# A Mamba-2 layer with a quantized FFN on one core: the scan's output kept channel by token

## The chip, the core and the metric

The kernel runs on one core of a Trainium2 chip. Its engines are TensorE (PE in the profile; PEld are its weight loads), VectorE (DVE), ScalarE (ACT), GpSimd (POOL) and SyncE (SP), which here only issues DMAs. Each engine runs its own list of instructions in order; semaphores join the lists. The metric is the time of one execution on the device in microseconds. Before the change three runs took 2036.19, 2038.20 and 2038.89 us, median 2038.2.

## What is computed

The input x has 1024 tokens of 512 numbers. The output is x1 + LN(ffn(LN(x1))) with x1 = x + LN(mamba(LN(x))). The FFN is not touched by the change. The Mamba part, cut to what matters:

```python
proj = LN(x) @ in_proj_w.T              # gate 8192 | x 8192, B 1024, C 1024 | dt 128
hBC  = silu(causal_conv4(proj[x, B, C]))
x, Bm, Cm = ...                         # 128 heads of 64; 8 groups of 16 heads share B and C (128 states)
dt = softplus(dt + dt_bias); A = -exp(A_log)
# chunks of 128 tokens; acs = cumulative sum of A*dt inside a chunk
M       = (C @ B.T) * exp(acs_l - acs_s)   [l >= s]
Y_diag  = M @ (x * dt)
states  = B.T @ (x * dt * exp(acs_last - acs));  S(c+1) = S(c) * exp(acs_last) + states
Y_off   = (C @ S) * exp(acs)
y = Y_diag + Y_off + D * x
y = y * rsqrt(mean(y*y) + eps) * norm_w * silu(gate)
return y @ out_proj_w.T
```

Products with the weights are made in three parts, from a high and a low part of each operand (high x high, low x high, high x low), in the fp32r type. Products of the scan are in fp32, which TensorE makes in two passes (each is one record in the profile, with its own weight load).

## The kernel before

The prelude (to some 100 us) normalizes and transposes the input to xt_h and xt_l (512 x 1024, channel by token), computes dt, the cumulative sums and per-head tables, and the first projection units. A **unit** is one tile of 128 output channels of the in-projection over all 1024 tokens: 2 x 12 products of 512 columns, into two PSUM banks (`prod`); ScalarE starts the convolution from it (`tap0`), VectorE adds three taps (L699), ScalarE makes the tanh, VectorE the silu (L704).

The scan then runs over 16 **half-steps** of 8 heads (512 channels), two for each of the 8 groups; `groups` unrolls the first and the last group and loops over the other six. A half-step has 8 **slots**, one for each chunk of 128 tokens; n counts the slots from 0 to 127. In the slots 0, 1, 3, 4 and 6 a unit for the next half-step is computed as well (four tiles of x, one of B or C). So the order is written out by hand, slot by slot, the same on all engines.

On TensorE a slot (function `group` under `block.tensor`) makes: the unit, if there is one; four transposes of the last slot's gated output zg (`z_transpose`, L1001); the gate of this chunk, token by channel (`gate`, 12 products, L958); the read of the state, C @ S (`yoff`, L1067, 128x512); the new state (L1089); the eight diagonal products, one for each head, with the 128x128 mask-and-decay matrix lm as weights and 64 columns of xdt moving (L1096); the transposes of the next chunk of x (L991); C @ B.T and the transpose of B for the next chunk (L995, L996); and the output projection of the last slot, 12 products (`project_out`, L958).

VectorE multiplies lm by C.B (L882), makes z's low part from the transposed PSUM tile (L722), the gate's silu (L902), scales C @ S by exp(acs) (L909), decays and adds the state (L921, L931), adds D*x (xskip, L927) and the diagonal part (L715), applies the gate (L718) and adds the projection onto acc (L730). ScalarE makes the eight decays exp(acs_l - acs_s) (L544), the copies xtok and gb out of PSUM, the squares with their sum (L566), z's high part (L555) and the high parts of weights (L518, L532, L537). POOL makes xdec, xdt and xskip from xtok (L472, L476, L482), the causal mask (L422) and the low parts of weights (L382). SP loads weights and broadcasts the cumulative sums to all partitions (`load_abc`).

In the last half-step there are no units, and the steps of the residual and the second norm (`finish_dve`, `finish_pe`, ...) are woven into its slots.

## Time and profile before

| | |
|---|---|
| runs | 2036.19, 2038.20, 2038.89 us, median 2038.2 |
| profiled execution | span 2034.5 us from first to last instruction; the run's time is some 3.7 us more |
| TensorE busy | 1929.3 us, 95% |
| VectorE, POOL, ScalarE busy | 1530.5 us (75%), 1148.2 (56%), 1005.2 (49%) |
| mean granted TensorE clock | 0.975 |
| DMA | 145.63 MB, 20.7% of the 16 engines' time on the kernel's queue |

A record of a product on TensorE lasts longer than the distance to the next one, since products are pipelined; how long a piece of work takes there is read from start to start. The other engines work on one instruction after the other. "Idle before <-X" names the instruction whose semaphore ended the wait.

### The profile page before, as it was taken

The page shows a single profiled execution, that of the slowest core. Times are in us where ns is not written, and L with a number is a line of the kernel's source. Part 1 is how long each engine was busy: PE and PEld are TensorE (multiplying, and loading weights), DVE is VectorE, ACT ScalarE, POOL GpSimd, SP SyncE. Part 2 cuts the span into 40 slices and gives each one's busy share as a digit, 9 for nine tenths or more (in the row PEclk, how much of TensorE's full clock was granted, in tenths as well). Part 3 has the DMA queues.
Part 4 walks back from the last instruction along what each step waited for, and adds up shares of the span by engine and source line. Part 5 has one row for each costly group of instructions (what it writes and reads, how often), then busy time and mean ns, then how long its engine had stood idle before and what let it go on. Part 6 is the DMA issues. An engine that isn't in the chain of part 4 may idle for free. (4 is left out here: it accounts for less than half of the span.)

```text
span 2034.5 us, 30312 instructions
## 1 busy us (share of the span) xinstructions
PE 1929.3 (95%) x9704; PEld 1562.3 (77%) x9704; DVE 1530.5 (75%) x1847; ACT 1005.2 (49%) x2280; POOL 1148.2 (56%) x851
## 2 busy tenths in 40 slices
PE   6499999999999999999999999999999999998996
PEld 5378888888788878888788878887888788776885
DVE  7877787777687767778677757777776877796777
ACT  5355555454455545555545545554555555532431
POOL 3475647566555665665555645566557475742433
PEclk9799999999999999999999999999999999988998
DMA  2321212122122221221222112222112122201211
GB/s 102 110 100 69 86 67 83 63 76 78 46 74 71 73 83 67 79 72 68 67 78 76 60 55 73 81 73 79 67 68 81 63 92 67 89 21 42 73 46 42
DMA packets 55536, 145.63 MB, mean 72 GB/s; under 512 B 11841, under 2 KB 17089, under 8 KB 51266
## 3 DMA queue, kind: packets, MB, share of 16 engines
q1 hardware_dynamic: 55362, 143.46, 20.7%
q8 instruction: 91, 1.49, 0.3%
q14 instruction: 83, 0.68, 0.1%
HBM read 138.19 MB, written 5.25 MB: 71 GB/s over the span
## 5 line engine op out<-in xcount | busy, mean ns | idle before, releaser
L699 DVE SCALAR_TENSOR_TENSOR xch<-psum,cw,xch 128x1023 f32<-128x1023 f32 x180 | 229.7, 1276 | 240.1 <-ACT xch L522 240.0
L544 ACT ACTIVATE lm<-abc,tabs 128x128 f32<-128x128 f32 x1024 | 312.8, 388 | 42.1 <-POOL abc L422 37.3
L958 PE MATMUL psum<-xt_h,unit_wh 128*128 128x512 f32 x656 | 264.3, 403 | 39.9 <-issue 24.2
L476 POOL TENSOR_TENSOR xdt<-xtok,tabs 128x512 f32<-128x512 f32 x128 | 207.9, 1624 | 166.6 <-ACT xtok L549 166.6
L1096 PEld LDWEIGHTS psum<-xdt,lm 128*128 128x128 f32 x2048 | 249.8, 193 | 63.4 <-issue 52.3
L472 POOL TENSOR_TENSOR xdec<-xtok,tabs 128x512 f32<-128x512 f32 x112 | 149.5, 1335 | 248.5 <-ACT xtok L549 234.7
L958 PE MATMUL psum<-xt_l,unit_wh 128*128 128x512 f32 x656 | 261.5, 399 | 0.0
L958 PE MATMUL psum<-xt_h,unit_wl 128*128 128x512 f32 x656 | 260.9, 398 | 0.0
L1096 PE MATMUL psum<-xdt,lm 128*128 128x64 f32 x2048 | 244.7, 273 | 6.5 <-DVE lm L882 6.5
L882 DVE TENSOR_TENSOR lm<-lm,gb 128x1024 f32<-128x1024 f32 x128 | 187.5, 1465 | 62.0 <-ACT gb L551 41.7
L958 PE MATMUL psum<-gate_wh,xt_h 128*128 128x512 f32 x512 | 212.6, 415 | 0.7 <-ACT gb L551 0.7
L958 PE MATMUL psum<-out_wh,zt_h 128*128 128x512 f32 x512 | 212.9, 416 | 0.0
L958 PE MATMUL psum<-gate_wl,xt_h 128*128 128x512 f32 x512 | 202.5, 395 | 0.0
L958 PE MATMUL psum<-out_wl,zt_h 128*128 128x512 f32 x512 | 202.2, 395 | 0.0
L958 PE MATMUL psum<-out_wh,zt_l 128*128 128x512 f32 x512 | 202.2, 395 | 0.0
L958 PE MATMUL psum<-gate_wh,xt_l 128*128 128x512 f32 x512 | 199.8, 390 | 0.0
L522 ACT ACTIVATE xch<-psum,cw 128x1024 f32<-128x1024 f32 x64 | 77.2, 1207 | 246.5 <-PE psum L958 246.4
L382 POOL TENSOR_TENSOR out_wl<-raw,out_wh 128x512 fp32r<-128x512 f32 x64 | 95.9, 1528 | 170.5 <-ACT out_wh L537 170.5
L958 PEld LDWEIGHTS psum<-xt_h,unit_wh 128*128 128x128 f32 x656 | 127.2, 194 | 70.1 <-issue 39.1
L665 ACT ACTIVATE zg<-psum 128x512 f32<-128x512 f32 x128 | 76.4, 597 | 207.4 <-PE psum L958 207.4
L482 POOL TENSOR_TENSOR xskip<-xtok,dskip 128x512 f32<-128x512 f32 x128 | 175.6, 1372 | 0.0
L382 POOL TENSOR_TENSOR gate_wl<-raw,gate_wh 128x512 fp32r<-128x512 f32 x64 | 97.9, 1531 | 117.6 <-ACT gate_wh L532 117.6
(172 smaller groups left out, 4288.1 us busy)
## 6 DMA issues: line engine op xcount, KB each, us to landing
abc<-acs_scratch SPq DMA_DIRECT2D x128, 512.0 KB, 3.8
unit_raw<-w_unit SPq DMA_DIRECT2D x79, 256.0 KB, 2.6
raw<-w_out SPq DMA_DIRECT2D x16, 1026.0 KB, 5.0
raw<-w_gate SPq DMA_DIRECT2D x16, 1024.0 KB, 4.8
f_raw<-w_unit SPq DMA_DIRECT2D x20, 256.0 KB, 2.6
down_raw<-w_down SPq DMA_DIRECT2D x11, 256.0 KB, 2.8
acc<-x SPq DMA_DIRECT2D x2, 1024.0 KB, 6.5
tables_scratch<-xch SPq DMA_DIRECT2D x1, 2048.0 KB, 7.6
```

What stands on the lines that cost most here:

```text
L382: pool.tensor_tensor(dst, src, high.bitcast(F32), ALU.subtract).then_inc(sem[done], 1)
L472: pool.tensor_tensor(heads(xdec[:, :]), heads(xtok[:, :]), per_head(tb[:, 2, c, :]), ALU.mult).then_inc(sem["xdec"], 1)
L476: pool.tensor_tensor(heads(xdt[:, :]), heads(xtok[:, :]), per_head(tb[:, 3, c, :]), ALU.mult).then_inc(sem["xdt"], 1)
L482: pool.tensor_tensor(heads(xskip[:, :]), heads(xtok[:, :]), per_head(dskip[half][:, :]), ALU.mult).then_inc(sem["xskip"], 1)
L522: act.activation(dst, prod, ACT.Identity, bias=w[:, 4:5], scale=w[:, 3:4]).then_inc(sem[done], 1)
L544: last = act.activation(lm[c % 2][:, h, :], abc[c % 2][:, h, :], ACT.Exp, bias=tabs[half][:, 0, c, h:h + 1])
L665: act.activation(zg[:, :], p_gate, ACT.Tanh, scale=0.5).then_inc(sem["gate_tanh"], 1)
L699: dve.scalar_tensor_tensor(dst[:, j:TOK], prod[:, 0:TOK - j], w[:, 3 - j:4 - j], dst[:, j:TOK], ALU.mult, ALU.add).then_inc(sem["tap"], 1)
L882: dve.tensor_tensor(lm[c % 2][:, :, :], lm[c % 2][:, :, :], gb[:, 0, :].unsqueeze(1).to_broadcast([128, HH, CHUNK]), ALU.mult).then_inc(se ...
L958: mm = pe.matmul(dst, a, b, start=(i == 0), stop=(i == n - 1))
L1096: mm = pe.matmul(p_ydiag[:, hc], lm[c % 2][:, h, :], xdt[:, hc], start=True, stop=True)
```

## The change

The scan's output y is kept channel by token (128 channels of a pair of heads on the partitions, 4 x 128 tokens in the free dimension), in one PSUM bank `p_y`.

- The state read is made with the state as weights: four products of 128 columns (`yoff`, L1204). VectorE multiplies the bank in place by exp(acs), which now runs along the tokens and comes by DMA as `ebc` (`decay_off`, L964).
- The diagonal products add onto it: xdt of a head (64 columns) are the weights, its matrix (128 columns, in place in `abc`; lm is gone) moves. Even heads write partitions 0 to 63, odd heads 64 to 127, by `tile_position` (L1227).
- D is a scalar per partition: VectorE adds D*x from xch while it copies out of PSUM (`add_skip`, four operations of 128x128, L995). No xskip.
- The output projection takes y as it is; the z transposes are gone.
- The gate is computed channel by token, as four units for each half-step, held as silu in `sg`. There are now 18 units in a group; `jobs` says which slot makes which: in half 0 one in each slot and two in the slots 3 and 5, in half 1 one in each. Two pairs of banks take turns (`unit_pair`), the tanh is written back into the pair. The first half-step's four gate units stand in the prelude.
- C.B and the transpose of B are made once per group, in half 1 of the group before (`next_g`), and held in `gst`.
- The sum of squares is over partitions now: POOL adds squares into `ssq` (`add_squares`), two small products in the end sum them.
- SP: `load_abc` for the next slot waits for the last slot's diagonal products; `load_ebc` makes two more loads in a slot; the chunk-decay table moves into tabs.

The core of the diff, TensorE and VectorE:

```diff
-            def z_transpose(m):
-                pe.wait_ge(sem["z"], m + 1)
-                for i in range(XT):
-                    mm = pe.transpose(p_tr[:, i * 128:(i + 1) * 128], zg[:, i * 128:(i + 1) * 128], ident[:, :])
-                mm.then_inc(sem["ztr"], 1)
...
+        FULL = {0: [(0, "conv", 0, 0)], 1: [(1, "gate", 0, None)], 2: [(2, "conv", 1, 1)],
+                3: [(3, "bc", 0, 2), (4, "gate", 1, None)], 4: [(5, "conv", 2, 3)],
...
-                            pe.matmul(p_yoff, bc[:, 1, sl], state[:, :], start=True, stop=True).then_inc(sem["yoff"], 1)
+                            for i in range(XT):
+                                mm = pe.matmul(tiled(p_y)[:, i, :], state[:, i * 128:(i + 1) * 128], c_now[:, sl],
+                                               start=(i == 0), stop=(i == XT - 1), skip_group_check=True)
+                            mm.then_inc(sem["yoff"], 1)
...
-                        for h in range(HH):
-                            hc = slice(h * HEAD_P, (h + 1) * HEAD_P)
-                            mm = pe.matmul(p_ydiag[:, hc], lm[c % 2][:, h, :], xdt[:, hc], start=True, stop=True)
+                            if c > 0:
+                                pe.wait_ge(sem["yoff_e"], 7 * hs + c)
+                            for h in range(HH):
+                                mm = pe.matmul(tiled(p_y)[64 * (h % 2):64 * (h % 2) + 64, h // 2, :], xdt[:, h * HEAD_P:(h + 1) * HEAD_P],
+                                               abc[c % 2][:, h, :], start=(c == 0 and h < 2), stop=(h >= HH - 2),
+                                               tile_position=(0, 64 * (h % 2)), skip_group_check=True)
...
+                        early_out = c == 0 or len(todo) == 2 or not todo
+                        if todo:
+                            unit_first(0)
+                            if c == 0:
+                                out_before()
+                            yoff()
+                            unit_second(0)
+                        else:
+                            yoff()
+                        if len(todo) == 2:
+                            out_before()
+                            unit_first(1)
+                            unit_second(1)
+                        new_state()
+                        if not todo:
+                            finish_pe(c)
+                            out_before()
+                        ydiag()
+                        next_tokens()
+                        next_g()
+                        if not early_out:
+                            out_before()
...
+                                dve.tensor_tensor(tiled(p_y), tiled(p_y), ebc[:, :, :], ALU.mult).then_inc(sem["yoff_e"], 1)
...
+                            for i in range(XT):
+                                out_y = dve.scalar_tensor_tensor(
+                                    tiled(y[:, :])[:, i, :], xch[half][:, i, sl], dcol[:, bass.ds(hs * XT + i, 1)],
+                                    tiled(p_y)[:, i, :], ALU.mult, ALU.add)
+                            out_y.then_inc(sem["y"], 1)
```

How instructions move, first on TensorE, slot 1 of the first half-step, from the state read to C.B (names: `lm` or `abc` the matrices of the heads, `gb` or `gst` C.B and transposed B). Before:

```order
L1067 MATMUL psum<-state,bc 128x512 [waits yoff_e,s_new]
L1089 MATMUL psum<-xdec,gb 128x512 [waits s_new,xdec]
L1096 MATMUL psum<-xdt,lm 128x64 [waits y,xdt,mmat]
L1096 MATMUL psum<-xdt,lm 128x64 x7
L991 MATMUL psum<-ident,xch 128x128 [waits gate_silu,zl]
L991 MATMUL psum<-ident,xch 128x128 x3
L995 MATMUL psum<-bc 128x128
L996 MATMUL psum<-ident,bc 128x128
```

And now; the state read stands between the two halves of a unit, and the rows left out are its second half:

```order
L1204 MATMUL psum<-c_now,state 128x128 [waits y,s_new]
L1204 MATMUL psum<-c_now,state 128x128 x3
...
L1217 MATMUL psum<-xdec,gst 128x512 [waits gb,s_new,xdec]
L1227 MATMUL psum<-abc,xdt 64x128 [waits yoff_e,xdt,mmat]
L1227 MATMUL psum<-abc,xdt 64x128 x7
L1082 MATMUL psum<-ident,xch 128x128 [waits xtok]
L1082 MATMUL psum<-ident,xch 128x128 x3
L1058 MATMUL psum<-out_wh,zt_h 128x512 [waits zl,out_l]
```

Between them the two rows of C.B are gone, the state read is four products instead of one, and the diagonal products wait for `yoff_e`, VectorE's product onto the bank, where before they waited for the last slot's y.

On VectorE, a slot without a convolution before (slot 2), from the mask product to the gate's product:

```order
L882 TENSOR_TENSOR lm<-lm,gb 128x1024 [waits gb,lmat]
L722 TENSOR_TENSOR zt_l<-psum,zt_h 128x512 [waits zh,outp]
L902 SCALAR_TENSOR_TENSOR zg<-zg,psum 128x512 [waits gate_tanh]
L909 TENSOR_TENSOR y<-psum,tabs 128x512 [waits ysq,yoff]
L921 TENSOR_TENSOR state<-state,tabs 128x512 [waits s_new,yoff]
L927 TENSOR_TENSOR y<-y,xskip 128x512 [waits yoff_e,xskip]
L931 TENSOR_TENSOR state<-state,psum 128x512 [waits s_dec,states]
L715 TENSOR_TENSOR y<-y,psum 128x512 [waits y_sum,ydiag]
L718 TENSOR_TENSOR zg<-y,zg 128x512 [waits gate_silu,y]
```

And slot 4 now, which has a convolution unit:

```order
L793 COPY acc<-psum 128x512 [waits outp]
L787 TENSOR_TENSOR zt_l<-y,zt_h 128x512 [waits zh]
L964 TENSOR_TENSOR psum<-psum,ebc 128x512 [waits yoff,ebc_in]
L782 TENSOR_TENSOR abc<-abc,gst 128x1024 [waits gb,lmat]
L984 TENSOR_TENSOR state<-state,tabs 128x512 [waits s_new,yoff]
L988 TENSOR_TENSOR state<-state,psum 128x512 [waits s_dec,states]
L995 SCALAR_TENSOR_TENSOR y<-xch,dcol,psum 128x128 [waits ydiag]
L995 SCALAR_TENSOR_TENSOR y<-xch,dcol,psum 128x128 x3
L766 SCALAR_TENSOR_TENSOR xch<-psum,cw,xch 128x1023 [waits tap0]
L1005 TENSOR_TENSOR y<-y,sg 128x512 [waits y,sq]
L766 SCALAR_TENSOR_TENSOR xch<-psum,cw,xch 128x1022 [waits tap]
L766 SCALAR_TENSOR_TENSOR xch<-psum,cw,xch 128x1021 [waits tap]
```

The decay of the state read is the third instruction instead of the fourth and writes back to PSUM; the mask product is made for the next slot and stands behind it; the four operations with dcol take the place of the two additions; the last two taps stand behind the gate's product, in front of the next slot's first instruction.

## Rows read from the trace of the kernel before

**Rows 1.** The page: busy us of each engine, share of the span, instructions.
```profile
PE 1929.3 (95%) x9704; PEld 1562.3 (77%) x9704; DVE 1530.5 (75%) x1847; ACT 1005.2 (49%) x2280; POOL 1148.2 (56%) x851
```

**Rows 2.** Timeline of TensorE, 440 to 451 us: start, length, engine, line, operation, tiles.
```profile
440.10 0.60 PE L1001 MATMUL psum<-ident,zg 128*128 128x128 f32 x4
...
443.29 1.02 PE L1067 MATMUL psum<-state,bc 128*128 128x512 f32 x2
444.15 1.02 PE L1089 MATMUL psum<-xdec,gb 128*128 128x512 f32 x2
445.00 1.90 PE L1096 MATMUL psum<-xdt,lm 128*128 128x64 f32 x16
446.74 0.61 PE L991 MATMUL psum<-ident,xch 128*128 128x128 f32 x4
447.18 0.39 PE L995 MATMUL psum<-bc 128*128 128x128 f32 x2
447.40 0.27 PE L996 MATMUL psum<-ident,bc 128*128 128x128 f32 x1
447.43 0.48 PE L958 MATMUL psum<-out_wh,zt_h 128*128 128x512 f32 x1
447.75 0.39 PE L958 MATMUL psum<-out_wh,zt_l 128*128 128x512 f32 x1
447.98 0.39 PE L958 MATMUL psum<-out_wl,zt_h 128*128 128x512 f32 x1
...
450.30 1.02 PE L1067 MATMUL psum<-state,bc 128*128 128x512 f32 x2
```

**Rows 3.** Timeline of TensorE, 336 to 558 us: the state reads of four slots.
```profile
336.07 1.02 PE L1067 MATMUL psum<-state,bc 128*128 128x512 f32 x2
...
469.18 1.02 PE L1067 MATMUL psum<-state,bc 128*128 128x512 f32 x2
...
484.82 1.02 PE L1067 MATMUL psum<-state,bc 128*128 128x512 f32 x2
...
557.66 1.02 PE L1067 MATMUL psum<-state,bc 128*128 128x512 f32 x2
```

**Rows 4.** Windows: stretch, length, each engine's busy time, clock, DMA share, GB/s.
```profile
117.00:1738.00 1621.00, 1595.93 (x8218) 1293.37 (x8217) 1213.67 (x1415) 844.52 (x2000) 965.45 (x715) 0.99 0.22 74
1738.00:1859.00 121.00, 103.49 (x502) 81.25 (x502) 97.13 (x175) 46.18 (x119) 58.17 (x51) 0.91 0.08 26
```

**Rows 5.** Groups by line and shape: busy us, mean ns, idle before and releaser.
```profile
L882 DVE TENSOR_TENSOR lm<-lm,gb 128x1024 f32<-128x1024 f32 x128 | 187.5, 1465 | 62.0 <-ACT gb L551 41.7 <-issue 15.5 <-ACT lm L544 4.9
L482 POOL TENSOR_TENSOR xskip<-xtok,dskip 128x512 f32<-128x512 f32 x128 | 175.6, 1372 | 0.0
...
L718 DVE TENSOR_TENSOR zg<-y,zg 128x512 f32<-128x512 f32 x128 | 116.2, 908 | 4.4
```

**Rows 6.** Timeline, ScalarE and POOL, around 448 and 550 us.
```profile
447.75 2.44 ACT L544 ACTIVATE lm<-abc,tabs 128x128 f32<-128x128 f32 x8
...
549.85 2.18 ACT L537 ACTIVATE out_wh<-raw 128x512 fp32r<-128x512 f32 x4
...
550.55 6.02 POOL L382 TENSOR_TENSOR out_wl<-raw,out_wh 128x512 fp32r<-128x512 f32 x4 [15.51 <-ACT out_wh L537]
```

**Rows 7.** Timeline, end of the prelude: last silu, and TensorE's second slot.
```profile
98.63 1.22 DVE L704 SCALAR_TENSOR_TENSOR bc<-th_u,bc 128x1024 f32<-128x1024 f32 x1 [1.13 <-ACT th_u L528]
...
111.00 0.78 PE L958 MATMUL psum<-xt_h,unit_wh 128*128 128x512 f32 x1
```

**Rows 8.** Timeline: VectorE in the last slot, TensorE at the FFN start.
```profile
1833.08 0.69 DVE L715 TENSOR_TENSOR y<-y,psum 128x512 f32<-128x512 f32 x1
...
1834.41 0.54 DVE L743 TENSOR_SCALAR bc_next<-xch,mv,rstd 128x512 f32<-128x512 f32 x1
...
1839.52 0.68 DVE L722 TENSOR_TENSOR zt_l<-psum,zt_h 128x512 fp32r<-128x512 f32 x1
...
1859.01 0.77 PE L1331 MATMUL psum<-xt_h,unit_wh 128*128 128x512 f32 x1 [1.68 <-PEq L140]
```

More of the change, by code:

```diff
@@ L210, in heads, with next_group @@
+        def next_group(g, half):
+            return (g + 1, 0) if half == 2 else (g, half)
         def heads(ap):
@@ L464, in group @@
                         start = first and half == 0 and c == 0
+                        more = not (last and half)
                         tb = tabs[half]
@@ L937, in group @@
-                        if not start:
-                            add_out(n - 1, (c - 1) % NCH, first and n <= NCH)
-                        if last and half == 1:
-                            finish_dve((first_stats, c - 1), (input_low, c - 4))
+                                dve.wait_ge(sem["states"], k + 1)
+                                dve.wait_ge(sem["s_dec"], 6 * hs + c)
+                                dve.tensor_tensor(state[:, :], state[:, :], p_state, ALU.add).then_inc(sem["s_new"], 1)
@@ new lines, in group @@
+                        if not (first and half == 0 and c < 2):
+                            add_out(n - 2, (c - 2) % NCH, first and n - 2 < NCH)
+                        if not start:
+                            z_low(n - 1)
+                        if len(todo) == 2:
+                            unit_silu(jobs(half, last, c - 1)[-1])
+                            unit_taps(0, (1,))
+                            decay_off()
+                            unit_taps(0, (2, 3))
+                        else:
+                            decay_off()
```

921 lines of the change are left out of this document (516 added, 405 removed).

## Prediction

> **What bounds the kernel now.** I read the busy shares first. TensorE is busy for 95% of the span, VectorE for 75% [rows 1], and the granted clock is 0.99 of full through the scan [rows 4]. A share alone doesn't say that TensorE sets the pace, so I then read one slot of the scan in order of time [rows 2]. Below, a slot is one chunk of 128 tokens in one half-step of 8 heads. From one state read to the next (443.29 to 450.30) TensorE never stands still: state read Y 0.86 us, new state S 0.85, the eight diagonal products D 1.74, transposes of x T 0.44, C.B and its transpose G 0.25, output projection O 2.87, in all 7.01. The four z transposes and the gate product (440.10 to 443.29) take 3.19, of which the transposes are 0.44, like T. The first long product behind a short one starts its successor after 0.32 (447.43 to 447.75), the others after 0.23. So a slot is 10.20, and one with a projection unit (two passes of 12 products over 512 tokens) 15.64 [rows 3], the unit U thus 5.44.
>
> Check against the period: a half-step has eight slots and five units, and its first slot no Y and its last no S: 8 x 10.20 + 5 x 5.44 - 1.71 = 107.1 us. The trace has 107.2 (336.07 to 443.29) [rows 2, 3]. So in the steady state TensorE waits for nobody; what is taken off its queue comes off the time, as long as no one else is late. Two places differ. The loop's edge costs 7.2 us more (443.29 to 557.66 is 114.4) [rows 2, 3]; it comes five times and I leave it as it is. And the last half-step with the tail, from 1738 to the FFN at 1859, is 121 us for 82 us of listed work; VectorE is busy for 97 of them, and the granted clock is 0.91 [rows 4]. From 1859 nothing is changed.
>
> **The change, part by part**, against the profiled execution: span 2034.5, 3.7 less than the median of 2038.2. I carry the 3.7 through.
>
> Transposes of z: with y kept channel by token they go. 0.44 x 120 slots before the last half-step = -53.
>
> C.B and the transpose of B once per group: in the same stretch 120 pairs become 56, and eight more stand in the prelude. 64 x 0.25 = -16.
>
> Gate as units: per half-step 96 products of 512 columns before, four units of 24 after, so equal work. But four of these units move into the prelude: -22 behind it.
>
> Y: one product of 512 columns in two passes becomes four of 128 in eight passes. The product C.B has that shape and its two passes take 0.22 (447.18 to 447.40) [rows 2], so 8 x 0.11 = 0.87: no change. It now stands between the halves of a unit, and each step from a short fp32 product to a long one cost 0.09 above: +0.09 x 105 = +9.
>
> D: sixteen passes, each with 128 weight columns and 64 moving ones, become sixteen with 64 weight columns and 128 moving. Now a pass takes 1.74 / 16 = 0.109 us. With 128 of both it is 0.11 as well (C.B) and the moving side doubles, so the nearest rows give 1.74 again. The ends: 0.98 if products of neighbouring heads overlap (first rival), 2.4 if each slot twice waits for the array to empty (second). I take 1.74, since the row with 128 moving columns is the nearest.
>
> VectorE loses the skip addition and the separate y addition and gains four 128x128 operations for skip and sum. A 512 column operation takes 0.69 [rows 8], of which I count 0.6, since the next one starts before its record ends; for 128 columns I estimate 0.2 each, between a quarter of it (0.15) and half of it (0.30). A slot has base work of add_out 0.6, z_low 0.6, decay 0.6, mask 1.4, state 1.2, skip 0.8, gate 0.8 = 6.0; a convolution unit adds 4.9, a gate unit 1.2. For half 0 (six convolutions, four gates) that is 82 us against TensorE's 8 x 6.76 + 54.4 - 1.7 = 107; for half 1, 73 against 98. POOL loses xskip (1.37) and gains two half-width additions (some 0.75 each, from xskip's row) [rows 5]. So neither becomes the bound by its sum, and it is the order that counts. I walked one slot with a convolution unit, TensorE's start as 0: unit half to 2.7, Y to 3.6, unit to 6.3, S to 7.2, D to 8.9, T to 9.4, O to 12.2. D now waits for the decay that VectorE multiplies onto Y in place. VectorE comes to it behind the last slot's taps (to 1.9), add_out and z_low (to 3.1), and ends it at 4.3; D needs it at 7.2. The slack is 2.9 us. The next slot's Y needs the new state (about 8) and y (9.8) at 14.9. In the doubled slots 3 and 5 D stands 15 us behind the start, with more slack.
>
> One place has none. At a half-step's start ScalarE splits W_out (2.2 us for four [rows 6]) before it copies the next tokens, POOL makes the low parts (6.0 us for four [rows 6]), and only then xdec, xdt and the mask, after which come the decays (2.4 [rows 6]) and on VectorE, in order, mask and silu. By hand xdt of slot 1 comes 0.3 late for D, and the silu that frees the unit buffer for slot 2 about 1 us late; in half 1 the first unit waits in its place some 1.4 us for the copy of the group's G, queued behind the W_out splits. I take 1.3 us x 15 = +20 (0 to 60: each us more on this chain costs 15).
>
> Prelude: VectorE is its bound, its last silu ends at 99.85 and TensorE's second slot begins at 111.00 [rows 7]. Added to VectorE: four gate silus of 1.2 and the first mask, less 1.1 of a tanh wait now filled: the last ends near 104.5. Then eight C.B pairs (2.0), the copies out of PSUM (1.5), T, token copy, decays 2.4, mask, D and T: second slot at 117. +6 (+2 to +15).
>
> Last half-step: the gate work goes from it (0 products), but O now stands before D, so one serial chain runs per slot: y, square 0.7, gate 0.6, finishing steps up to 4.5 (1834.41 to 1839.52, less one sum into acc of 0.6 [rows 8]), add_out and z_low 1.2, O 2.9, D 1.7, skip 1.0, thus 8 to 12.7 us a slot, 86 us in all, and up to 110 at the lower clock. Before, D of its last slot had ended when y was summed at 1833.08, 95 us in; the tail from there to 1859.01 is 26 [rows 8], and some 22 after. Taken as 0 (-13 to +15).
>
> Sum: -53 - 16 - 22 + 9 + 20 + 6 + 0 = -56. Span 1978.5, with 3.7 around it **1982 us**.
>
> **The rivals.** First, D overlaps. The heads alternate between two halves of the array's columns, so the second pass of one head and the first of the next may run at once: nine pass times for sixteen, 0.98 instead of 1.74. 119 x 0.76 = 90 less, of which the chain at a half-step's start, which doesn't get shorter, keeps some 13: 1905 us. For it: within a half nothing is shared but the moving rows. Against it: in the rows of before each pass starts strictly after the last [rows 2], and no row has two halves. The Trainium skill's TensorEngine Tiling (Array Packing), Key Properties, says that different tiles can run weight loads and products in parallel; no row of this case shows a tiled product.
>
> Second, going in and out of the split array costs. A 512 column product lasts 0.39 though its successor starts 0.23 later [rows 2], so waiting for its end costs 0.16, and if the weight load behind it then stands uncovered, about as much again: twice a slot 38 to 76 us over 119 slots, taken as 46: 2028 us. Against it: nothing in the trace marks such a switch. The same page and section says that a change of tiling mode, not of the tile alone, drains the engine; no row shows it. With both rules at once it would be 1905 + 46 = 1951.
>
> Third, and slower than before: VectorE comes late to the decay in every slot. It stands in order behind add_out, z_low and the last slot's taps, and D stands behind it, and behind D y, the square and the gate. This decides from a lateness of 2.9 us on; what is beyond it is paid in each slot with a convolution behind it, some 60. For it: operations whose operands all lie in SBUF, like zg (0.91 in the mean, against 0.69 for a sum out of PSUM [rows 8]) and mask (1.47), stretch when POOL runs [rows 5], and VectorE's idle time is only 25%. To lose the whole gain it takes 1 us in each of the 60; with 1.5 us: 2072 us. Against it: the silu holds 1.22 and now reads PSUM [rows 7], and the sums leave 20%.
>
> Fourth, the change does what it says, but prelude and last half-step take their upper bounds: 2006 us.
>
> **How the numbers follow.** Forecast 0.42, overlap 0.28 (with or without the switch's price), switch alone 0.15, VectorE late 0.10, long ends 0.05. Under 1905 and over 2032 I leave a tenth each. Faster by over 0.2% (4 us, about what can be told here): 0.42 + 0.28 + 0.05 and most of the switch's case, 0.86; within it 0.02; slower 0.12.
>
> **What would show it.** The half-step's period: 107 in half 0 and 98 to 99 in half 1, each with 1 to 1.5 us of stall near slots 1 and 2. D 1.7 from its first pass to T; 1.0 speaks for the overlap. A gap in front of D and of the first product behind it with no releaser speaks for the switch; a wait of D for VectorE's product with ebc for the third rival. Second slot at 117, FFN at 1803. The forecast is wrong if D differs by over 0.3 us, or if TensorE waits over 3 us per half-step.

## Result, and the profile after

The changed kernel takes 2026.03 us (median of 4 runs, 2020.85 to 2027.77), the kernel before 2037.23 beside it: ratio 0.9941, 95% interval 0.9927 to 0.9955. It is faster by 0.6%, 11 us, and not by the 56 us forecast. The profiled execution took 2026.3 us and spans 2024.5, so 1.8 us stand around the span; the 3.7 us of the forecast came from setting a median beside another execution's span. The busy row of its page (columns as in [rows 1]):

```profile
PE 1833.6 (91%) x9704; PEld 1443.8 (71%) x9704; DVE 1529.7 (76%) x2047; ACT 989.8 (49%) x2022; POOL 1101.4 (54%) x981
```

TensorE's busy time fell by 95.7 us, the span by 10.0. So its time outside its work grew by 85.7 us, from 105 to 191; part of the work that is left runs slower too, at a mean granted clock of 0.960. The windows show where (columns as in [rows 4]). They are cut at like marks: at the state read of slot 1 in the third half-step (336.07 before, 345.15 now), at the same in the last half-step (1747.54 and 1727.25), and where the FFN starts (1859.01 and 1849.30). First the kernel before, then the changed kernel:

```profile
336.00:1747.50 1411.50, 1386.91 (x7141) 1124.11 (x7141) 1050.73 (x1230) 731.37 (x1738) 833.97 (x617) 0.99 0.22 74
1747.50:1859.00 111.50, 93.99 (x449) 73.35 (x448) 92.03 (x167) 41.91 (x107) 54.19 (x48) 0.90 0.08 26
```

```profile
345.00:1727.00 1382.00, 1302.19 (x7132) 1021.94 (x7130) 1062.37 (x1405) 723.23 (x1536) 796.72 (x725) 0.98 0.29 92
1727.00:1849.00 122.00, 80.28 (x388) 59.23 (x388) 87.29 (x167) 34.10 (x80) 55.23 (x56) 0.78 0.12 37
```

In the scan TensorE's work is 85 us less and its idle time 55 more, 79.8 for 24.6. The last half-step and the tail are 10.5 us longer, 122.0 for 111.5, with 14 us less work in them and a clock of 0.78 for 0.90.

The 24.6 us before are five waits at the loop's edge, for which the profile shows no releaser. They are nearly gone, first before, then now:

```profile
PE psum L958 <- issue: 24.2, 5, 5.0
PE psum L1058 <- issue: 2.3, 5, 0.8
```

Why they are short now no run shows.

One slot of the changed kernel on TensorE, to be laid beside [rows 2] (the same columns):

```profile
453.03 1.02 PE L1217 MATMUL psum<-xdec,gst 128*128 128x512 f32 x2
453.98 1.09 PE L1227 MATMUL psum<-abc,xdt 128*64 128x128 f32 x16
455.01 0.66 PE L1082 MATMUL psum<-ident,xch 128*128 128x128 f32 x4
455.50 0.39 PE L1087 MATMUL psum<-bcn 128*128 128x128 f32 x2
455.72 0.27 PE L1088 MATMUL psum<-ident,bcn 128*128 128x128 f32 x1
457.65 0.47 PE L1058 MATMUL psum<-xt_h,unit_wh 128*128 128x512 f32 x1 [1.65 <-ACT gst L751]
```

D is 1.03 us from its first pass to the transposes (453.98 to 455.01), where it was 1.74. That is the first rival, whose figure was 0.98. The steps S to D (0.95 for 0.85) and T to G (0.49 for 0.44) grew by a tenth or less. A slot with one unit and no wait takes 11.68 us in a first half and 12.01 in a second; with my terms and D at 1.74 it was to be 12.3 and 12.5, so some 0.1 to 0.2 us of D's 0.71 went back into these steps. The last of these rows is the other side: a wait of 1.65 us that the kernel before did not have.

TensorE's waits by what ended them (engine, line, releaser's line: us in all, times, longest), the largest:

```profile
PE psum L1102 <- DVE ss L829: 25.6, 5, 7.0
PE psum L1087 <- DVE xch L771: 18.9, 13, 2.5
PE psum L1058 <- DVE bcn L771: 17.2, 14, 2.7
PE psum L1204 <- DVE y L995: 17.0, 7, 10.9
PE psum L1227 <- DVE psum L964: 15.3, 10, 2.1
PE psum L1058 <- ACT gst L751: 11.4, 7, 1.7
```

L1087 is C.B, L1204 the state read, L1227 the diagonal product, L1102 the sum of squares in the last half-step's finishing work (the residual and the second norm). All but the last row wait for VectorE, which is busy for 76%. So I measured each slot's length: the time from one state read to the next, averaged over the seven full half-steps of each kind, in the trace of the changed kernel, with the length without waits (a double slot has one unit, 5.44 us, more; the last column holds slots 7 and 0, less one Y and one S):

```
slot                1      2      3      4      5      6    7 and 0   sum
first half       15.56  11.68  20.64  11.73  17.95  11.68   25.31   114.6
 without waits   11.68  11.68  17.12  11.68  17.12  11.68   21.6    102.6
second half      16.02  12.01  12.52  12.01  12.01  12.01   23.32    99.9
 without waits   12.01  12.01  12.01  12.01  12.01  12.01   22.3     94.4
```

Slots 2, 4 and 6 stand at their floor, and so does slot 5 of the second half. The rest, 17.5 us in a pair of half-steps, lies in slot 1 of both halves (3.9 and 4.0), slot 3 (3.5 and 0.5), slot 5 (0.8) and the steps from one half-step to the next (3.7 and 1.0). The loop's edge is within the 1.0: where it lies in the step from a second half, that step takes 2.0 us more than elsewhere; before it took 7.3 more. The rows show the larger ones. Slot 1 of the first half, here of the third half-step (timeline: start, length, engine, line, tiles, [idle before <- releaser]):

```profile
342.16 5.49 POOL L419 TENSOR_TENSOR out_wl<-raw,out_wh 128x512 fp32r<-128x512 f32 x4 [4.89 <-ACT out_wh L568]
344.69 1.81 DVE L1005 TENSOR_TENSOR y<-y,sg 128x512 f32<-128x512 f32 x1 [0.24 <-ACT sq L589]
346.43 2.69 DVE L766 SCALAR_TENSOR_TENSOR xch<-psum,cw,xch 128x1022 f32<-128x1022 f32 x2
347.62 1.04 POOL L512 TENSOR_TENSOR xdec<-xtok,tabs 128x512 f32<-128x512 f32 x1
349.63 1.62 DVE L787 TENSOR_TENSOR zt_l<-y,zt_h 128x512 fp32r<-128x512 f32 x1
351.18 0.69 DVE L964 TENSOR_TENSOR psum<-psum,ebc 128x512 f32<-128x512 f32 x1
352.01 1.98 PE L1227 MATMUL psum<-abc,xdt 128*64 128x128 f32 x16 [2.10 <-DVE psum L964]
```

```profile
352.00:354.00 2.00, 1.99 (x17) 1.67 (x18) 0.70 (x1) 2.00 (x6) 1.79 (x3) 0.50 0.14 42
```

Beside POOL's work the gate's product takes 1.81 and z's low part 1.62 us, where 0.7 is the shortest of both; the taps, which read PSUM, keep their 1.3. The decay of Y then comes 2.10 us late, and D behind it runs at the lower of the two clock levels, 1.2 GHz (granted clock 0.50 in the window shown): its record is 1.98 us long for 1.09. The Trainium skill (SBUF — State Buffer, "SBUF: two separate sides") says that VectorE and GpSimd lock each other out of a shared port when a VectorE operation has two SBUF inputs and the GpSimd operation reads SBUF. These rows agree: the two that stretch have both operands in SBUF, the taps and the decay have one in PSUM. Over the whole trace the gate's product takes between 0.68 and 1.83 us while POOL runs, and the decay never over 0.70; so an operation with both operands in SBUF can stretch there and need not.

Slot 3, a double one:

```profile
385.60 0.63 ACT L551 ACTIVATE unit_wh<-unit_raw 128x512 fp32r<-128x512 f32 x1 [7.36 <-DMA unit_raw<-w_unit]
386.13 1.01 ACT L559 ACTIVATE psum<-bcn 128x1024 f32<-128x1024 f32 x1
387.18 1.23 DVE L771 SCALAR_TENSOR_TENSOR bcn<-psum,bcn 128x1024 f32<-128x1024 f32 x1 [1.17 <-ACT psum L559]
388.46 0.50 PE L1058 MATMUL psum<-xt_h,unit_wh 128*128 128x512 f32 x1 [1.65 <-DVE bcn L771]
```

ScalarE stands 7.36 us for a weight transfer with the tanh behind it in its order; the product that frees the unit's PSUM pair waits for the tanh, TensorE for the product. Slot 1 of the second half, and then the start of the last half-step:

```profile
466.28 1.73 DVE L782 TENSOR_TENSOR abc<-abc,gst 128x1024 f32<-128x1024 f32 x1 [1.36 <-ACT abc L576]
467.94 1.21 DVE L771 SCALAR_TENSOR_TENSOR xch<-psum,xch 128x1024 f32<-128x1024 f32 x1
469.20 0.49 PE L1087 MATMUL psum<-bcn 128*128 128x128 f32 x2 [2.44 <-DVE xch L771]
```

```profile
1707.47 0.39 SPq L380 DMA_DIRECT2D xch<-x  x1
1707.90 0.58 SPq L319 DMA_DIRECT2D abc<-acs_scratch  x1
1720.64 1.09 POOL L453 TENSOR_SCALAR_AFFINE_SELECT abc<-abc 128x1024 f32<-128x1024 f32 x1 [10.51 <-DMA abc<-acs_scratch]
1724.24 1.23 DVE L782 TENSOR_TENSOR abc<-abc,gst 128x1024 f32<-128x1024 f32 x1 [12.68 <-ACT abc L576]
1727.25 2.05 PE L1204 MATMUL psum<-c_now,state 128*128 128x128 f32 x8 [10.89 <-DVE y L995]
```

The silu product stands behind the mask product for the next slot. And the 2 MB load of x goes out 0.4 us before slot 1's decay rows, which come 10.5 us late; through mask, decays and mask product that reaches y and the next state read.

The groups that answer to [rows 5] (the mask product takes 1.42 us in the mean for 1.47, the gate's product 1.02 for 0.91), and the page's row of transfers (before: 55536 packets, 145.63 MB):

```profile
L782 DVE TENSOR_TENSOR abc<-abc,gst 128x1024 f32<-128x1024 f32 x128 | 182.2, 1424 | 124.0 <-ACT abc L576 123.5
L995 DVE SCALAR_TENSOR_TENSOR y<-xch,dcol,psum 128x128 f32<-128x128 f32 x512 | 143.1, 342 | 27.8 <-PE psum L1227 27.4
L1005 DVE TENSOR_TENSOR y<-y,sg 128x512 f32<-128x512 f32 x128 | 130.9, 1023 | 60.9 <-ACT sq L589 60.9
L1227 PE MATMUL psum<-abc,xdt 128*64 128x128 f32 x2048 | 144.0, 284 | 15.6 <-DVE psum L964 15.3
```

```profile
DMA packets 142454, 174.36 MB, mean 86 GB/s; under 512 B 9553, under 2 KB 106065, under 8 KB 140242
```

### The profile page after: what moved, and what is told of

Same layout as the page of the kernel before. It is cut to its first block and busy times, and to the rows that moved or that the text cites. A ratio compares the mean times of both kernels' runs of the same rounds, so it can differ in the third digit from the quotient of the medians.

```text
span 2024.5 us, 30999 instructions
## 1 busy us (share of the span) xinstructions
PE 1833.6 (91%) x9704; PEld 1443.8 (71%) x9704; DVE 1529.7 (76%) x2047; ACT 989.8 (49%) x2022; POOL 1101.4 (54%) x981
## 5 line engine op out<-in xcount | busy, mean ns | idle before, releaser
L1058 PE MATMUL psum<-xt_h,unit_wh 128*128 128x512 f32 x1168 | 475.6, 407 | 44.2 <-DVE bcn L771 17.2
L1058 PE MATMUL psum<-xt_l,unit_wh 128*128 128x512 f32 x1168 | 461.7, 395 | 0.0
L1058 PE MATMUL psum<-xt_h,unit_wl 128*128 128x512 f32 x1168 | 460.1, 394 | 0.0
L576 ACT ACTIVATE abc<-abc,tabs 128x128 f32<-128x128 f32 x1024 | 313.4, 389 | 159.2 <-POOL abc L453 159.2
L419 POOL TENSOR_TENSOR unit_wl<-unit_raw,unit_wh 128x512 fp32r<-128x512 f32 x142 | 207.2, 1459 | 162.6 <-ACT unit_wh L551 162.3
L782 DVE TENSOR_TENSOR abc<-abc,gst 128x1024 f32<-128x1024 f32 x128 | 182.2, 1424 | 124.0 <-ACT abc L576 123.5
L1058 PEld LDWEIGHTS psum<-xt_l,unit_wh 128*128 128x128 f32 x1168 | 222.0, 190 | 50.8
L1058 PEld LDWEIGHTS psum<-xt_h,unit_wl 128*128 128x128 f32 x1168 | 222.6, 191 | 43.9
L453 POOL TENSOR_SCALAR_AFFINE_SELECT abc<-abc 128x1024 f32<-128x1024 f32 x128 | 150.9, 1179 | 151.6 <-DMA abc<-acs_scratch 150.5
L1227 PEld LDWEIGHTS psum<-abc,xdt 128*64 128x64 f32 x2048 | 112.7, 139 | 104.1 <-issue 95.9
L995 DVE SCALAR_TENSOR_TENSOR y<-xch,dcol,psum 128x128 f32<-128x128 f32 x512 | 143.1, 342 | 27.8 <-PE psum L1227 27.4
L1227 PE MATMUL psum<-abc,xdt 128*64 128x128 f32 x2048 | 144.0, 284 | 15.6 <-DVE psum L964 15.3
```

The costliest lines, as they stand in the source:

```text
L419: pool.tensor_tensor(dst, src, high.bitcast(F32), ALU.subtract).then_inc(sem[done], 1)
L453: pool.affine_select(out=a, in_=a, compare_op=ALU.is_ge, fill=BIG, base=0, pattern=[[0, HH], [1, CHUNK]], channel_multiplier=-1).then_inc( ...
L576: last = act.activation(a, a, ACT.Exp, bias=tabs[half][:, 0, c, h:h + 1])
L782: dve.tensor_tensor(a, a, gst[:, c, 0, :].unsqueeze(1).to_broadcast([128, HH, CHUNK]), ALU.mult).then_inc(sem["mmat"], 1)
L995: out_y = dve.scalar_tensor_tensor(tiled(y[:, :])[:, i, :], xch[half][:, i, sl], dcol[:, bass.ds(hs * XT + i, 1)], tiled(p_y)[:, i, :], AL ...
L1058: mm = pe.matmul(dst, a, b, start=(i == 0), stop=(i == n - 1))
```

## Experiments

All are edits of the changed kernel. Changes in us are against it, over the ratios to the kernel before (0.9941 for it); most intervals are 3 to 4 us to each side.

**Is D short by overlap, and what is its time worth?** d_order:

```diff
-for h in range(HH):
+for h in (0, 2, 4, 6, 1, 3, 5, 7):
```

> The eight heads of ydiag in the order 0 2 4 6 1 3 5 7, so that neighbouring products write the same half of the columns; nothing else. Theory (the two column halves of TensorE overlap where neighbours alternate between them): D goes from 1.03 us back to about 1.74 us, +0.7 us in each of 128 slots, which is 90 us of TensorE's work; as TensorE is 91 per cent busy and some 12 slots in a half-step-pair wait for VectorE anyway, 60 to 90 us of it show, 2085 to 2115 us. Rival (the VectorE, POOL and ScalarE chain sets the pace, TensorE's work hardly counts): D longer all the same, but the time grows by under 25 us. Second rival (D is short for another cause than the overlap): D stays near 1.03 us and the time within 0.2 per cent of 2026.

Ratio 1.0021 (1.0004 to 1.0037), 16 us slower.

```profile
455.21 1.58 PE L1227 MATMUL psum<-abc,xdt 128*64 128x128 f32 x16
456.72 0.66 PE L1082 MATMUL psum<-ident,xch 128*128 128x128 f32 x4
```

D takes 1.51 us for 1.03, so the overlap of neighbours in different halves of the columns is shown. The single passes in the two traces show it too. In the changed kernel they start in pairs, 0.006 us apart, and a pair starts 0.109 us after the last. In d_order each starts 0.109 us after the last one of its half; only where the even heads give way to the odd ones do the passes of both halves run beside each other, about four from each. That is why D came back to 1.51 and not to the 1.74 of the expectation, which is sixteen times 0.109: this order leaves a part of the overlap in place. Of 0.48 us x 128 = 61 us a quarter shows, which is what the first rival said of the time. Slots without waits pay in full (12.15 for 11.68, 12.50 for 12.01); the waiting ones, slot 1 above all (14.12 for 15.56), absorb it.

**Is that so of all of TensorE's work?** extra_t repeats the four transposes of a slot:

```diff
-for i in range(XT):
+for i in 2 * list(range(XT)):
     mm = pe.transpose(p_tr[...], xch[par][:, i, sl], ident)
```

> Every slot's four transposes to tokens are done twice, the second time over the same output: 0.41 us more of TensorE's work in each of 128 slots, 52 us, the work of the z transposes that the change took away. Theory (waits for the other engines hide about three quarters of TensorE's work, as in d_order): 10 to 18 us over 2026, 2036 to 2044 us. Rival (the d_order result was special to that product, and removed TensorE work is worth its length, as forecast): 40 to 52 us, 2066 to 2078 us.

Ratio 1.0133 (1.0117 to 1.0150), 39 us for 54 (slots without waits are 0.42 longer). By its median it is just under the rival's range, and its interval reaches into it; the theory is refuted. To see whether chance lay in one of the two, the changed kernel and d_order ran side by side again, as after_2 and d_order_2.

> The changed kernel once more, unedited, beside d_order on one chip. Theory (times and clock repeat): ratio 0.992 to 0.996 against before, 2022 to 2030 us, granted clock 0.958 to 0.963. Rival (a profiled execution's clock is chance, 0.96 to 0.97 in the same kernel): the clock of this execution is 0.965 or more, and slot 1 of the first halves, 15.4 us in the first trace, is near 14.0 as in most edited kernels.

> d_order once more, on the same chip as the changed kernel. Theory (longer diagonal products fill part of TensorE's waits and the clock falls less often, so little of 60 us shows): 12 to 20 us over the changed kernel on this chip, clock 0.970 or more. Rival (the first comparison was off by chip or chance): 30 to 45 us over it, in proportion to extra_t.

0.9940 (0.9926 to 0.9953) and 1.0036 (1.0022 to 1.0050), 20 us apart; clocks 0.965 and 0.971. Time and ratio of the changed kernel repeat, its clock does not (0.960 and 0.965 for one kernel), and slot 1 of the first halves takes 15.15 us, between what theory and rival said. So the low price of d_order is no chance, the clock of one execution says little, and where the work stands is the likely cause. The transposes stand behind waits (slot 7 waits for a silu in front of them, 1.07 us at 441.45) and in front of the token copy that POOL starts from; D stands in front of that wait. The slots fit: 7 and 0 of the second half take 25.60 us in extra_t, 24.16 in d_order, 23.32 in the changed kernel. That this alone makes the difference is argued, not shown.

**VectorE's order.** silu_first, on ScalarE and VectorE:

```diff
 z_high(n - 1)
-if len(todo) == 2:
+if c % 2 and todo:
     old_tanh()
 decays(n + 1, ...)
-if c % 2 and len(todo) == 1:
-    old_tanh()
...
 decay_off()
+if c % 2 and todo:
+    unit_silu(jobs(half, last, c - 1)[-1])
 mask_next()
-if c % 2 and len(todo) == 1:
-    unit_silu(jobs(half, last, c - 1)[-1])
```

> In odd slots with one unit the tanh (ScalarE) stands ahead of the eight decays and the unit's last product (VectorE) ahead of the mask product, as the double slots have it. Theory (VectorE's fixed order makes TensorE wait: the mask product for the next slot, 1.2 to 1.7 us, stands ahead of what this slot's transposes and C.B wait for): the waits of 1.07 us (slot 7, half 0) and 2.44 us (slot 1, half 1) for VectorE's xch go, 1 to 3 us per half-step, 15 to 40 us less, 1986 to 2011 us. Rival (VectorE's work per slot is what bounds, its order does not matter): the same lateness appears at the next slot's D, within 5 us of 2026.

0.9789 (0.9772 to 0.9807), 31 us less, within the theory's range. Slot 1 of the second half falls from 16.02 to 12.01, its floor; TensorE's 18.9 us of waits for xch at C.B are not in its list any more.

**VectorE's amount.** no_skip copies p_y to y and leaves out the skip term D*x.

> Leaves out the skip term D*x: y is copied from PSUM in one VectorE operation of 512 columns instead of four of 128, so VectorE has about 0.45 us less in each of 128 slots (1.12 us from the first to the end of the four; a 512-column operation is 0.69 us), 57 us of its work; TensorE's work is untouched. Theory (VectorE's queue is what TensorE waits for in the half-steps' first, double and last slots): the waits of TensorE shorten by 0.4 us in each of some 5 slots per half-step pair and by as much in every slot of the last half-step, 15 to 30 us less, 1996 to 2011 us. Rival (the waits come from POOL, ScalarE and the transfers, VectorE only stands between): under 6 us less. Second rival (VectorE's total work bounds): all 57 us, 1970 us.

0.9878 (0.9861 to 0.9894), 13 us less for some 57 us of VectorE's work: between the theory's range and the first rival's, far from the second. VectorE's order is worth more than its sum.

**POOL's out_w subtractions.** pool_late moves all four behind the mask of slot 1, out_split only the last two:

```diff
+if c == 1:
+    out_low(hs, (2, 3))     # pool_late: out_low(hs)
...
 if c == 0:
-    out_low(hs)
+    out_low(hs, (0, 1))     # pool_late: nothing
```

> POOL's four subtractions of out_w (5.5 us) move from slot 0 of a half-step behind the mask of slot 1. Theory (start of a half-step: POOL's out_low stands ahead of xdec, xdt and the mask of slot 1 and slows VectorE's gate product and taps beside it, 1.81 and 1.35 us where 0.69 and 1.2 are usual; D of slot 1 then waits 2.1 us for VectorE and runs at the lower clock, 15.4 us for a slot of 11.7): slot 1 falls to 12 to 13 us, 2.5 to 3.5 us in 15 half-steps, 35 to 50 us less, 1975 to 1990 us. Rival (VectorE's own work between the two D is longer than the slot, 12.2 us of rows in a slot with a conv unit, and the slow rows come with any POOL work): the slow rows move to slot 1 and the time falls by under 10 us.

> POOL's four out_w subtractions: two in slot 0 of a half-step, two behind the mask of slot 1. Theory (the start of a half-step is held by these 5.5 us wherever they stand in one piece: ahead of xdec as in the changed kernel, or ahead of the projection as in pool_late, 2.69 us): both waits shorten, slot 1 takes 12.5 to 14 us in both halves, 18 to 30 us under 2026, 1996 to 2008 us. Rival (pool_late's 16 us were all there is, VectorE holds the first half's slot 1): 2008 to 2014 us.

pool_late: 0.9862 (0.9840 to 0.9884), 16 us less, between the two. The wait moved:

```profile
348.59 0.50 PE L1058 MATMUL psum<-out_wh,zt_h 128*128 128x512 f32 x1 [2.69 <-POOL out_wl L419]
```

Slot 1 takes 16.58 us in the first half (worse) and 13.09 in the second. out_split: 0.9737 (0.9721 to 0.9754), 42 us less, more than I expected: 12.90 and 12.04.

```profile
341.98 1.09 PE L1229 MATMUL psum<-abc,xdt 128*64 128x128 f32 x16 [1.01 <-DVE psum L966]
```

```profile
342.00:344.00 2.00, 2.00 (x23) 1.74 (x24) 2.00 (x2) 1.95 (x3) 2.00 (x2) 1.00 0.28 35
```

D's wait is halved, and D keeps the full clock (granted 1.00, its record 1.09 us; 0.50 and 1.98 without this edit). This slot shortened by 2.7 us where the wait did by 1.1. So this is the place that the forecast named, at three times its price (3.9 us a half-step for 1.3). In the second halves either this edit or silu_first alone brings slot 1 from 16.02 to its floor (12.04 and 12.01): 28 us of their 42 and 31 are the same 28.

**The double slots.** double:

```diff
 tap0(...)                      # ScalarE, double slot, j == 0
+tanh_conv(...)
 split(1)
-tanh_conv(...)
...
+unit_loads((0,))               # SP
 load_ebc(c + 1, hs * HH)
-for j ...: load_unit(...)
+unit_loads((1,))
```

> Two edits for the double slots (3 and 5 of the first half): ScalarE takes the tanh of the first unit ahead of the split of the next but one unit's weights, which waits for its transfer; and SP issues the slot's first unit load ahead of the row loads that wait for VectorE's decay product. Theory (TensorE stands 0.5 to 2.7 us at the start of slots 4 and 6 for the product bcn, which waits for the tanh, which stands behind the weight split, which waits 7 us for a transfer issued late): the 17.2 us of waits for bcn go, 12 to 20 us less, 2006 to 2014 us. Rival (VectorE's own queue with the mask product and the state is late at this place, the tanh only little later): bcn comes under 0.5 us earlier and the time moves by under 5 us.

The edit for SP stands in every slot with a unit, not in the double ones alone. 0.9783 (0.9767 to 0.9800), 32 us less, more than expected; slot 3 18.16 for 20.64, slot 5 17.83. The waits for bcn fell only from 17.2 us to 7.9. tanh_only has the first of the two:

> Only the first edit of double: ScalarE's tanh of a double slot's first unit ahead of the weight split that waits for its transfer; the transfer itself is issued as late as before. Theory (the late transfer holds both: the split of the next unit's weights then ends at 387.6 where TensorE wants it at 386.8): the waits for bcn go to waits for unit_wl of 0.8 us, about half of double's 32 us, 2008 to 2016 us. Rival (the tanh's place is all): 1994 to 1999 us as with both. Second rival (the transfer is all): within 4 us of 2026.

0.9904 (0.9888 to 0.9921), 8 us less: less than the theory's 10 to 18 and more than the second rival's 4, far from the first rival. The wait for bcn falls from 17.2 us to 1.6 and comes back as

```profile
PE psum L1058 <- POOL unit_wl L419: 26.2, 12, 8.3
```

where it was 9.1. So the tanh's place alone is worth 8 us and the earlier transfer brings the other 24; SP had the transfer behind a row load that waits for VectorE's decay product. The transfer alone, without the tanh, was not run.

**The copy of C.B.** gst_first:

```diff
-if c == 0: out_high(hs)
+if c == 0 and half == 0: out_high(hs)
 tok_copy(n + 1)
 if half == 1: copy gst
+if c == 0 and half == 1: out_high(hs)
```

> In slot 0 of the second half ScalarE copies the tokens and the new C.B and B (gst) ahead of the four splits of out_w (2.2 us) and no longer behind them. Theory (making C.B once per group put a copy on ScalarE for which the next slot's unit waits, 1.65 us in each of 7 groups, 11.4 us): the wait goes, 8 to 12 us less, 2014 to 2019 us. Rival (the splits of out_w, now 1 us later, hold POOL and through it slot 1's xdec and diagonal as much longer): within 4 us of 2026.

1.0040 (1.0022 to 1.0058), 20 us slower: worse than either. The wait for gst falls from 11.4 to 5.5 us, and

```profile
PE psum L1092 <- DVE xch L776: 31.8, 11, 4.3
```

grew from 18.9: slot 1 of the second half takes 19.53 us. The out_w splits start POOL's long step, and now they start later: slot 1 is 3.5 us longer. That this chain is the reason is argued; for it speaks that the same edit costs only 1.6 us there once POOL's step is cut in two (13.64 in best2, 12.01 in best3).

**The last half-step.** x_later issues x in slot 1, x_pieces in eight parts, fin_late puts the finish's squares behind D:

```diff
-if last and half == 1 and c == 0: load x1      # ahead of load_abc
 load_ebc(c + 1, hs * HH)
+if last and half == 1 and c == 1: load x1      # x_later
+if last and half == 1: load x1[:, c, :]        # x_pieces
...
 if not todo:
-    finish_pe(c)
     out_before()
 ydiag(); next_tokens()
+if not todo: finish_pe(c)                      # fin_late
```

> The 2 MB load of x in the last half-step is issued in slot 1 behind the slot's own loads, and no longer ahead of slot 1's decay rows. Theory (the decay rows of slot 1 queue behind the x load; they are loaded only one slot ahead now): the wait of 10.9 us on the state read at 1727 falls under 2 us, 8 to 11 us less in all, about 2016 us. Rival (the x load takes the same bandwidth one slot on and holds up slot 3's rows, or the first residual, by as much): under 3 us less.

0.9932 (0.9914 to 0.9949), 2 us less, which can't be told from nothing: the rival. The wait came back one slot later, as long as before:

```profile
1739.42 0.98 PE L1203 MATMUL psum<-c_now,state 128*128 128x128 f32 x3 [11.68 <-DVE y L994]
```

> The x load of the last half-step goes out in eight pieces of 256 KB, one in each slot behind that slot's rows, instead of 2 MB at once; this follows x_later, where the wait of 10.9 us came back as 11.7 us one slot later. Theory (2 MB take 9 us of all transfer engines, and the decay rows, one slot ahead, can't be early wherever it stands): no wait for y over 3 us is left in the last half-step, 8 to 11 us less than 2026, 2015 to 2018 us. Rival (the ring through VectorE sets the last half-step, each slot takes as long anyway): under 4 us less.

0.9891 (0.9875 to 0.9908), 10 us less, as the theory said. The waits for y fall from 17.0 us to 9.0, the longest from 10.9 to 3.3 (a little over what I had said).

> In the last half-step TensorE's two columns of squares (finish) stand behind the diagonal product and the transposes of the slot and no longer ahead of the output projection. Theory (TensorE waits 25.6 us in five slots there for VectorE's previous finish steps, and VectorE then for TensorE's D): the five waits of up to 7.0 us go or fall to a few tenths, and 10 to 20 us of it show in the time, 2006 to 2016 us. Rival (the last half-step is a ring through VectorE, whose own work there, 87 of 122 us, with ScalarE and POOL between, sets its length): the wait moves to another row and the time moves by under 5 us.

0.9967 (0.9952 to 0.9982), 5 us slower, hardly clear of the intervals. The 25.6 us fall to 6.3 and come back at the projection:

```profile
PE psum L1058 <- DVE zt_l L787: 36.1, 13, 8.3
```

8.0 before. That fits the rival: in the last half-step each engine waits for the next in a ring, and TensorE's wait moves with its order but is not what sets the length.

**Together.** best1 has silu_first, out_split, double, x_later and fin_late.

> All edits that are correct together: the early tanh and silu in odd slots, x loaded in slot 1, both edits of the double slots, the late finish, and POOL's four out_w subtractions two in slot 0 and two behind the mask of slot 1. Theory (each takes a wait of its own: 32 us for the silu, 16 for POOL's order and a little more for the two halves of it, 15 for the double slots, 10 for the finish, 3 to 8 for x): 1940 to 1965 us. Rival (the waits share one slack, VectorE at 78 per cent): no more than 10 us below the silu edit alone, 1980 to 1994 us.

0.9682 (0.9661 to 0.9703), 1974.5 us, 53 less: above the theory's range, below the rival's. The single edits add up to 102 us; 28 of them are counted twice, in slot 1 of the second halves, the rest of the gap is open.

best2 has silu_first, out_split, double, x_pieces and gst_first:

> The early tanh and silu in odd slots, both edits of the double slots, POOL's out_w subtractions two and two, ScalarE's copy of C.B first, and x in pieces; the finish of the last half-step stays ahead of the projection, as in the changed kernel. Theory (waits of their own): against 1974 us with the late finish and x in one piece, 5 us for the finish, 8 to 11 for x, 6 to 10 for the copy, 1950 to 1958 us. Rival (VectorE, over 90 per cent busy in the first halves, gives nothing more): 1965 to 1974 us.

> best2 with the heads of the diagonal product in the order 0 2 4 6 1 3 5 7, which takes 0.49 us longer in each of 128 slots (63 us of TensorE's work), and of which 16 us showed in the changed kernel's time. Theory (the other engines' waits hid three quarters of it, and with them shortened TensorE sets the pace in more slots): 30 to 50 us over best2. Rival (TensorE's work is hidden by VectorE as before): 12 to 20 us over best2.

best2: 0.9653 (0.9633 to 0.9672), 1965.9 us, which is the rival's range; its reason does not hold, for VectorE is busy for some 80% of the first halves in these traces and not over 90. best2_order: 0.9806 (0.9790 to 0.9822), 31 us over it, at the lower end of the theory. The same 61 us of TensorE's work, worth 16 to 20 in the changed kernel, are worth 31 here.

> best2 without ScalarE's copy of C.B ahead of the out_w splits. Theory (that edit costs 1.6 us in slot 1 of seven second halves here, 13.65 us against 12.01 in best1, and 20 us in the changed kernel): 1951 to 1958 us. Rival (with POOL's work halved there it costs nothing): 1963 to 1968 us.

best3: 0.9612 (0.9596 to 0.9629), 1960.4 us, between the two: 8 us under best2 by the ratios. It is the fastest version, 3.9% under the kernel before and 3.3% (67 us) under the changed one. Its page:

```profile
PE 1806.9 (92%) x9704; PEld 1423.9 (73%) x9704; DVE 1522.2 (78%) x2047; ACT 990.8 (51%) x2022; POOL 1098.6 (56%) x981
```

Its second halves take 95.2 us, floor and loop's edge; its first halves 111.3 for 102.6, with slots 1 (12.90), 3 (19.82) and 7 and 0 (25.75) still over. What holds those I did not follow further.

## Why the prediction was wrong

From 1978.5 to 2024.5 us of span, 46 us are missing. By the marks:

- Prelude: the second slot starts at 125.1 (T at 124.75, 0.41 long), not 117: 8 us. VectorE's last gate silu ends at 110.5, not 104.5.
- The 15 half-steps up to the last one: by the forecast's 1803 for the FFN and the 111.5 us ahead of it, the last one's first state read was to be at 1691.5; it came at 1727.25. Less the prelude and some 9.7 us of the x load's wait that leaves 18 us.
- x load: 10 us. I had left this out. The decay rows, loaded one slot ahead, now stood behind 2 MB.
- Last half-step and tail, from that state read: 122.05 (1727.25 to 1849.30), for 111.5 before: 10.6. My bounds held it.

The 18 us are what is left of larger errors on both sides.

**D as sixteen passes, one after the other,** was the first step to fail. The length of a pass was right, 0.109 us; but two run at once, and D takes 1.03 for 1.74, 0.71 x 119 = 85 us less work. The first rival was right on the mechanism; d_order shows it. The price of going in and out of the split array, the second rival, was some 0.2 us a slot, not 0.3 to 0.6: D starts 0.10 us later behind S than before, and the transposes start 0.20 us behind D's last pass instead of 0.109. Its 2028 us are close to the measured 2026 by luck. The Trainium skill (TensorEngine Tiling (Array Packing), Key Properties) has both rules. That tiles run in parallel is borne out here, 1.03 us against 1.51. Of the drain at a change of mode no more than these 0.2 us a slot is to be seen.

**"But four of these units move into the prelude: -22 behind it"** took the 22 us from the wrong stretch. Between the second slot and the last half-step TensorE makes 1064 x 3 products of units and gates in the changed kernel, and 584 x 3 and 480 x 3 in the kernel before, which is the same number. The gate work that went to the prelude is missing in the last half-step, and that one was taken as 0 all the same. So these 22 us were never to be gained in the scan.

**"So neither becomes the bound by its sum, and it is the order that counts"** was right, and not followed: I walked one slot and the half-step's start and gave stalls of 1.3 us x 15 = 20 (bound 60). Measured over the 15 half-steps are some 127 us above the slots' floor, without the x load. Of these 10 are the loop's edge, for which 36 stood, so the stalls proper are 117 us where 20 stood. (They hold the slower work at the lower clock behind a wait too.) Of it:

- Start of a half-step, mis-sized: the chain was named rightly, but VectorE's stretched operations beside POOL and the lower clock behind the wait were not in it. Slot 1 loses 3.9 us in the first halves and 4.0 in the second. out_split took 42 us off.
- Double slots: "D stands 15 us behind the start, with more slack". D had slack, the unit buffer had none: tanh and silu behind a late transfer. double took 32 us off.
- C.B once per group: -16 us of work, but it brought 18.9 us of waits for a silu and 11.4 for a copy. The copy's 1.6 us a group were in the walk (1.4), the silu's wait was not. Both silu_first and out_split remove it.

By the slots' lengths the five parts are: D -85, the loop's edge -27, the steps beside D +17, the misplaced units +22, the stalls +97. They come to +24 for the 18 measured; the rest is in the rounding of the terms.

The removed z transposes and C.B are real work taken away, but TensorE's terms count in full only where TensorE never waits. Here 61 us in D were worth 16 to 20, and 54 in T 39. The third rival (VectorE late to the decay in every slot) did not come: slots 2, 4 and 6 stand at their floor. The sign was right, and 2026 lies in my range by its upper end. The forecast's own test, over 3 us of waits a half-step, told against it: 12.0 and 5.5.

VectorE's four small operations span 1.12 us and not 0.8, 41 us more of its work in 128 slots; by no_skip, which took 57 us away for 13, an estimate is some 9 us of the time.

## What to carry to other kernels

When a change takes work from the engine that bounds, list for every other engine what stands in order in front of each operation it will now wait for, in the irregular slots first: behind the first wait only a part of what is taken off is a gain (16 to 39 us of some 60 here). Measure lengths slot by slot; a mean over a loop hides that half the slots are at their floor. When work moves from one stage to another, count the products of each stage on both sides, so that the saving is booked where it falls. Here the long step of a helper engine cost less when cut in two (42 us off) than when moved whole (16).

## What of the hardware was not expected

- Products of 64 weight columns that alternate between the two halves of the array's columns run in pairs: the two passes of a pair start 0.006 us apart, the next pair 0.109 us later, and 16 passes of 128 columns take 1.03 us. In the order 0 2 4 6 1 3 5 7, where only the middle overlaps, they take 1.51. Order of issue alone makes the difference.
- A wait of 2.1 us of TensorE costs more than itself: the granted clock behind it is 0.50, and D's record 1.98 us for 1.09. With a wait of 1.0 us the clock stayed at 1.00 and the slot was 2.7 us shorter.
- VectorE's gate product, with both operands in SBUF, took 0.68 to 1.83 us beside POOL; the decay, with one operand in PSUM, never over 0.70.
- Four operations of 128 columns out of PSUM span 1.12 us on VectorE, the copy of 512 that took their place in no_skip 0.69.
